# Two weight pieces in the value buffer, and a later split of the third context part

**Profile.** One profiled execution on the slowest core, in us unless ns is written; L12 is line 12 of the kernel. 1 busy time (PEld: TensorE's weight loads), 2 busy tenths in 40 slices (PEclk: granted clock), 3 DMA queues, 4 the chain that ended last, 5 costly groups with the idle time before them and its releaser, 6 DMA issues.

```text
span 404.4 us, 8430 instructions; the slowest of 8 cores (401.1 to 404.4 us)
## 1 busy us (share of the span) xinstructions
PE 381.1 (94%) x3339; PEld 161.1 (40%) x3339; DVE 327.2 (81%) x639; ACT 222.3 (55%) x388; POOL 276.4 (68%) x139
## 2 busy tenths in 40 slices
PE   0999999999979999999999999999899998999997
PEld 0354333343333334344333333333274443545444
DVE  1766999999979999999899998667568999695642
ACT  4275253744427787787878877999931323222210
POOL 1082486999955999999989999999932574243520
PEclk9999999999999999999999999999999999999999
DMA  7769999989994830240006000460000231323130
GB/s 188 228 209 235 305 237 268 330 297 295 334 345 155 240 102 2 63 149 2 2 2 210 2 2 2 106 205 8 28 0 10 44 69 37 78 54 78 28 78 26
DMA packets 41415, 51.06 MB, mean 126 GB/s; under 512 B 20112, under 2 KB 30240, under 8 KB 41120
## 3 DMA queue, kind: packets, MB, share of 16 engines
q1 hardware_dynamic: 36736, 33.74, 31.4%
q0 software_dynamic: 4608, 16.78, 12.8%
q10 hardware_dynamic: 32, 0.00, 0.0%
HBM read 29.11 MB, written 9.44 MB: 95 GB/s over the span
## 4 chain that ended last, share of the span: by engine, by line
PE 45%; DVE 20%; DMA 11%; SPq 8%; POOL 6%; ACT 5%; issue 3%; ACTq 0%; DVEq 0%; POOLq 0%
PE banks L1028 15%; PE banks L1086 9%; SPq L334 8%; PE banks L145 6%; PE banks L147 5%; PE banks L146 5%; DVE maxima L964 3%; DMA arena<-in_ctxT 3%; DMA arena<-in_x 3%; ACT arena L928 3%; DVE banks L535 3%; DMA arena<-in_w 3%; POOL arena L877 2%; DVE arena L1453 2%; PE banks L1092 2%
## 5 line engine op out<-in xcount | busy, mean ns | idle before, releaser
L928 ACT ACTIVATE arena<-banks 128x512 f32<-128x512 f32 x256 | 135.0, 609 | 29.1 <-PE banks L1028 28.2
L1028 PE MATMUL banks<-Q_stack,K_stack 98*32 98x512 f16 x1024 | 101.5, 381 | 0.7 <-ACT arena L928 0.3
L964 DVE TENSOR_REDUCE maxima<-banks 128x1 f32<-128x512 f32 x144 | 92.7, 686 | 7.0 <-PE banks L1028 7.0
L535 DVE CUSTOM_DVE_ANT_0 banks<-banks,arena 128x512 f32<-128x512 f32 x112 | 73.8, 723 | 5.7 <-PE banks L693 5.5
L1086 PE MATMUL banks<-arena,V 128*32 128x512 f32 x512 | 72.0, 594 | 0.7 <-ACT arena L910 0.7
L1028 PE MATMUL banks<-K_stack,Q_stack 97*32 97x512 f16 x576 | 65.6, 382 | 1.5 <-DVE maxima L964 0.7
L1260 POOL TENSOR_TENSOR arena<-arena 128x512 f16<-128x512 f32 x15 | 27.8, 1856 | 55.2 <-ACT arena L1317 41.9
L982 DVE TENSOR_TENSOR banks<-banks,arena 128x512 f32<-128x512 f32 (+1 forms) x59 | 48.3, 819 | 11.6 <-ACT arena L928 11.4
L877 POOL TENSOR_TENSOR arena<-arena 128x1536 f32<-128x1536 f32 (+1 forms) x16 | 51.3, 3204 | 6.5 <-ACT arena L928 6.3
L1028 PEld LDWEIGHTS banks<-Q_stack,K_stack 98*32 98x32 f16 x1024 | 32.4, 95 | 56.2 <-ACT arena L928 40.2
L882 POOL TENSOR_TENSOR arena<-arena 128x1536 f32<-128x1536 f32 (+1 forms) x16 | 51.2, 3198 | 2.3
(11 more groups left out here) (145 smaller groups left out, 538.6 us busy)
## 6 DMA issues: line engine op xcount, KB each, us to landing
arena<-in_w POOLq DMA_DIRECT2D x16, 512.0 KB, 10.8
w_spilled<-arena POOLq DMA_DIRECT2D x16, 512.0 KB, 8.9
K_stack<-w_spilled SPq DMA_DIRECT2D x6, 1024.0 KB, 8.2
arena<-in_ctxT SPq DMA_DIRECT2D x8, 512.0 KB, 12.2
K_stack<-arena SPq DMA_DIRECT2D x32, 128.0 KB, 7.9
K_stack<-V SPq DMA_DIRECT2D x16, 128.0 KB, 8.2
arena<-w_spilled SPq DMA_DIRECT2D x2, 1024.0 KB, 12.2
arena<-in_WkT SPq DMA_DIRECT2D x2, 512.0 KB, 6.0
```

The source lines that it names most:

```text
L535: dve.tensor_tensor_reduce(out=bank, in0=bank, in1=mask_b[:, c * N:(c + 1) * N], scale=1.0, scalar=LOWEST, op0=ALU.add, op1=ALU.max, accum ...
L928: act.activation(probs[u % 2, jj][:, h, :], banks[:, score_bank(SCORES * u + q), :], ACT.Exp).then_inc(exp_done, 1)
L964: dve.tensor_reduce(maxima[:, g, column:column + 1], bank, AX_X, ALU.max).then_inc(slot_free, 1)
L1028: last = pe.matmul(bank[at:at + W], left(slice(at, at + W)), right, start=True, stop=True)
```

**Old kernel.**

| what | us |
|---|---|
| kernel before, median of 3 runs (lowest, highest) | 408.76 (405.56, 410.22) |
| the profiled execution, its own time | 406.29 |
| span of its slowest core (all cores 401.1 to 404.4) | 404.4 |
| busy: TensorE, VectorE, GpSimd, ScalarE | 381.1, 327.2, 276.4, 222.3 |
| copies of the weights' high halves (L472), 16 of 1,048 ns, first and last start | 54.1, 121.6 |
| load of one piece, 512 KB, median from issue to landing | 10.8 |

**Task.**

```python
x = x + tanh(g_xattn) * attention(layernorm(x), ctx, mask)   # 16 heads of 32, 1024 queries, 2048 keys
xf = layernorm(x)
quant_mask = argmax(einsum('bl,lxy->bxy', xf @ m1, m2) + mb, axis=-1)   # one of 64 in each of 32 blocks
mid = einsum('ai,aji->aj', xf, w1p[j, quant_mask])
res = einsum('ai,aij->aj', relu(mid), w2p[j, quant_mask]) + b2
x = x + tanh(g_ffn) * res
```

**Change tried.** Pieces 0 and 1 now lie in `V`, in the rows that V1 fills, and are loaded before any context part is split; V1's first step waits until both are split. Pieces 2 and 3 go where c1 was, 4 and 5 where c2 was, and so on. ScalarE copies c2's high half after step K1,1 and no longer after V0,3. The pieces' steps were 17, 18, 19, 21, 22, 24, 25, 27, 28, 29, 31, 32, 34, 35, 37, 38; they are now 13, 15, 18, 20, 21, 22, 23, 25, 26, 28, 29, 30, 32, 33, 35, 36.

```diff
-    _first = number("K", 1, 1)
-    SPILL_STEPS = [_first + (len(STEPS) - _first) * i // SPILLS for i in range(SPILLS)]
+    EARLY_PIECES, SPARE_STEPS, C2_STEP = 2, 2, number("K", 1, 1)
+    _first, _later = number("V", 0, 1), number("V", 1, 1)
+    SPILL_STEPS = [_first, _first + 2, C2_STEP + 1, C2_STEP + 3] + [
+        _later + (len(STEPS) - SPARE_STEPS - _later) * i // (SPILLS - SPILL_RING) for i in range(SPILLS - SPILL_RING)]
+    C2_PIECE = sum(n < C2_STEP for n in SPILL_STEPS)
+    assert C2_PIECE == EARLY_PIECES
...
     def spill_place(n):
+        if n < EARLY_PIECES:
+            return V[:, ST + n * HALF:ST + (n + 1) * HALF, :]
+        n -= EARLY_PIECES
         return part(source(("c1", "c2")[n % SPILL_RING // 2]), n % 2)
...
-            if n + SPILL_RING < SPILLS:
+            if n >= EARLY_PIECES and n + SPILL_RING < SPILLS:
                 spill_load(n + SPILL_RING)
...
-
-        for i, name in enumerate(("c1", "c2")):
-            split_lo_of(name)
-            pool.wait_ge(split_lo[name], 2)
-            spill_load(2 * i)
-            spill_load(2 * i + 1)
+        for n in range(EARLY_PIECES):
+            spill_load(n)
+
         for n in range(SPILLS):
+            for at, name in enumerate(("c1", "c2")):
+                if n == at * C2_PIECE:
+                    split_lo_of(name)
+                    pool.wait_ge(split_lo[name], 2)
+                    spill_load(EARLY_PIECES + 2 * at)
+                    spill_load(EARLY_PIECES + 2 * at + 1)
             if n == C3_PIECE:
                 split_lo_of("c3")
             spill_split(n)
...
             elif name == "c2":
-                act.wait_ge(bank_filled, number("V", 0, ST - 1) + 1)
+                act.wait_ge(bank_filled, C2_STEP + 1)
...
             if kind == "V":
+                if c == 1 and at == 0:
+                    act.wait_ge(spill_lo, EARLY_PIECES)
...
-            if (kind, c, at) == ("V", 0, ST - 1):
+            if n == C2_STEP:
                 split("c2")
```

**Estimate beforehand.** The prediction placed the effect in the projection stage, with TensorE steps of 3.03 us and ScalarE emptying banks; most of the 1.2 us returns, 1 us is gained at the last values: minus 1 us, 407.8 us, range 404.6 to 411.2.

**After the run.** The edit cost 1.2% of the run time.

The changed kernel takes 410.96 us (median of 12 runs), the kernel before 406.29 us in runs taken beside it: a ratio of 1.0117, 95% interval 1.0093 to 1.0141. It is slower by about 4.7 us. The profiled execution took 411.03 us, its slowest core 409.3 us (all cores 403.3 to 409.3), against 404.4 us before.

A forecast was written before the change was run, and what follows sets the result against it.

The forecast's parts named there:

- the first wait: In the projection stage, ScalarE's wait for a 10.87 us weight load until 64.89 us; loading pieces 0 to 3 early removes it.
- the 1.2 us: TensorE's loss between the sets at 51.69 and 67.95 us; most should come back two steps later, at piece 4.
- The gain at the last values: At the last values, pieces ending two steps earlier free DMA engines for key stores: 1 of TensorE's 2.0 us regained.
- The other side: Early loads delay context parts and stores; four waits of some 1.2 us give 413.5 us; slower by over 1%: 0.08.

**Why the prediction was wrong.**

The prediction was 407.8 us, no change beyond 1%, with a gain of 1 us as the likeliest; measured were 410.96 us, a loss of 4.7 us (ratio 1.0117). That 410.96 us lies within the stated 404.6 to 411.2 us is luck: the range stood around 408.76 us, the median of three runs of the kernel before, and twelve runs of it gave 406.29 us.

**The main cause.** The change asks ScalarE for the weight pieces from number 4 on one or two steps of 3.0 us sooner than before, while the DMA engines, at 9 tenths and more, bring them hardly sooner (on the two slowest cores pieces 4 and 6 are copied at 71.34 and 80.76 us, before at 71.74 and 81.37; on no core do they come sooner by as much as the asking moved). ScalarE works in order, so it waits for pieces 4, 5 and 6 one after the other, 9.8 us in sum, while banks wait to be emptied: TensorE idles 1.54 us in the second values (V1) and 3.76 us in the third keys (K2) and comes back at half clock. With the steps of pieces 4 to 15 alone put back the kernel took 406.7 us against 407.7 us for the kernel before, ratio 0.9988 (0.9945 to 1.003): the whole loss went with them.

**Where the first wait goes: right.** The prediction put the loads of pieces 4 and 5 at about 60.7 us, the landing near 71.5 and the want of piece 4 at about 67. The trace has 59.5, 71.34 and 66.0. (The load from which it reasoned, at 53.99 us before, was issued behind the third context part, c2, and not the second as it says; no term hangs on that.)

**What that wait costs: the step that failed.** "So most of the 1.2 us should come back two steps later" means that the loss of the kernel before would recur for piece 4, at the price of one such wait. For piece 4 alone that was about right: TensorE idled 1.54 us. But the next two steps ask for pieces 5 and 6, each late too (1.87 and 2.58 us), with the copy of the fourth context part (c3, 1.99 us) between, so ScalarE never caught up before K2's first bank, which it emptied at 81.72 us (75.85 before). The sum put these two waits at nothing; in their place stand a gap of 3.76 us and the half clock behind it. Piece 5, which was to land with piece 4, was copied at 74.75 us, 3.4 us later, and piece 6, issued at 63.72 us, took 17.02 us where the prediction had 10.87 for each load that it priced. The Trainium skill (DMA: Bandwidth & Descriptors, section "Queues, rings and completion order") says that each DMA engine takes turns between the queues that have work for it, a packet at a time. Equal loads of 512 KB took 5.8 to 17.0 us on this core, which fits such sharing and does not prove it.

**What no term held: the clock.** Behind the gap of 3.76 us the granted clock was 0.50 from 84 to 88 us, and 0.68 in the two after; with the start at 83.31 us that cost 3.0 us. Five of the eight cores show such a drop behind one of their gaps, and the time is that of the slowest core. The Trainium skill (TensorE: Matmul & The Clock Gate, section "HAM oscillation — how this bites in real kernels") describes a kernel in which a wait for DMA sends TensorE back to half clock, so that the work behind each wait starts slow. The trace agrees on these five cores. In the kernel before with ScalarE held for 5 us ahead of K2's first bank, and nothing else, TensorE idled 2.88 to 4.73 us, the clock fell on six of the eight cores, and the time rose by 2.9 us (ratio 1.0072, 1.0034 to 1.011).

**The gain at the last values: it came, but not shown to come for the reason given.** The prediction gave 1 of the 2.0 us that TensorE lost at the last values (V3), where ScalarE waits for key stores, because the last pieces end two steps earlier. On the slowest cores TensorE idled 1.96 us there before and not at all after, and 2.3 us of the loss came back at that place. But a stage that arrives 7 us late finds its stores done anyway: in the kernel before with ScalarE held, where the pieces keep their steps, no core waited for the stores either. And with pieces 4 to 15 back at their old steps, so without the earlier end, two cores of the profiled execution waited (4.1 and 3.7 us) where seven did before, and TensorE idled at most 0.4 us for it.

**The other side as it was named: half right.** It named late loads in the second keys (K1), at 1.2 us of TensorE's time for each of four waits, 4.8 us in all. Loads came late one stage further on, in V1, and held up V1 and K2, and not at that price: on the slowest core there were 1.54, 0.22 and 3.76 us of gaps and 3.0 us of half clock, less the 1.2 us that the kernel before lost in V1 and the 2.3 us that came back at V3. That 4.8 is so near the measured 4.7 us is luck. It also named a standstill of ScalarE in the first values: ScalarE waited 0.8 to 2.7 us there for piece 0 on four cores, without a gap of 1 us in TensorE. Early loads that delay a context part were named too: in the changed kernel the late split of c2 hides most of the delay. With c2 split at its old place and the rest of the change kept, c2's second half was copied at up to 56.55 us (before: up to 50.43), TensorE idled up to 6.04 us in K1, and the time was 412.5 us against 407.7 us for the kernel before.

**Still open.** Whether the closer steps would pay if the loads of pieces 4 to 6 could be issued sooner. With these three moved back (and pieces 7 and 8 by one step, the others kept) about half of the loss remained (ratio 1.0056, 1.0022 to 1.009), and the wait moved to the end of the fourth keys (K3). This suggests, and doesn't show, that the DMA engines would have to bring all twelve faster, not only the first.

**What to carry to other kernels.**

A prefetch that starts earlier helps only as far as its lead lasts: follow the lead from buffer to buffer until it meets the resource that was busy before, and don't move the consumers forward beyond that point. When an engine works in order and also frees another's banks, price a row of late inputs as a row, not as one: the sum of the waits and of the work between them, less the slack that the banks give. And where a change opens a new gap in TensorE's work, look at the granted clock behind it, core by core, since the slowest core sets the time.

**What the runs showed of the hardware that was not expected.**

The length of a gap alone doesn't say whether the clock drops. In the changed kernel core 0 idled 3.15 us and stayed at 1.00, core 4 idled 3.26 us and fell to 0.57 in the 4 us behind it, and core 7 fell to 0.50 (74 to 76 us) behind a gap of only 2.18 us. In the kernel before, core 7 fell to 0.50 (126 to 128 us) behind a gap of 1.57 us that ended at 123.99, while core 0 stayed at 1.00 behind its 1.96 us at V3.

A granted clock between the levels of 1.2 and 2.4 GHz showed too. With the steps of pieces 4 to 15 put back, cores 6 and 7 were granted 0.81 for about 15 us, with TensorE never idle; core 6:

```profile
76.00:80.00 4.00, 4.00 (x23) 1.58 (x21) 4.00 (x12) 3.35 (x5) 4.00 (x3) 1.00 1.04 320
...
84.00:88.00 4.00, 4.00 (x19) 1.38 (x17) 4.00 (x13) 1.18 (x2) 3.70 (x4) 0.81 0.79 255
88.00:92.00 4.00, 4.00 (x22) 1.40 (x20) 3.80 (x10) 1.98 (x3) 3.46 (x4) 0.81 0.74 243
```

Those two were the slowest of that execution, 405.4 and 405.1 us against 400.1 to 403.1 on the others. All four executions of the experiments show this level, on two neighbouring cores at once and for some 4 to 16 us, in the stretch from 18 to 38 us as well; those of the kernel before and of the changed kernel show none. Why it fell there was not tried.
